# Three single-pass products in place of one two-pass product in the up projection, with new engine orders and PSUM banks

### Which function is being tuned?

```python
for i in range(6):                                   # DEPTH
    x = attn_layer(shift_tokens(x), Wqkv[i], qs[i], ks[i], Wo[i]) + x
    x = ffn_layer(shift_tokens(x), g[i], bln[i], W1[i], b1[i], W2[i], b2[i]) + x

def attn_layer(x, Wqkv, qs, ksc, Wo):                # 16 heads of 64, windows of 32
    q, k, v = split(x @ Wqkv, 3)                     # Wqkv is 128 x 3072
    q = rotary(l2norm(q) * qs, scale)
    k = rotary(l2norm(k) * ksc, 1 / scale)
    return local_attention(q, k, v) @ Wo             # each window sees itself and the one before

def ffn_layer(x, g, bln, W1, b1, W2, b2):
    xn = layernorm(x) * g + bln
    a, gate = split(xn @ W1 + b1, 2)                 # W1 is 128 x 682: the up projection
    return a * gelu(gate) @ W2 + b2
```

### What was edited?

The up projection becomes three fp32r products on a split input (`xg_hi`, `xg_lo`) and a split weight (`w1_hi`, `w1_lo`). The split weight has one buffer instead of two; W1 now arrives in the first 682 columns of the staging tile `w_new`, which it shares with Wqkv, and ScalarE and VectorE split it once a layer (GpSimd for layer 0). ScalarE computes the affine form of the normalised input twice, VectorE subtracts once. The orders of all five streams, the offsets of pieces to iterations, the banks, and the place and offset of the alignment of TensorE's instructions are new. Constants and weights:

```diff
-WLOADS = 7
+WLOADS = 6
 WCH = QKV // CH
 MASKED = -1.0e30
-DEEP = 5
-BLOCK, SLOT = 256, 92
-SPLIT_FROM = 2
+DEEP = 7
+BLOCK = 256
+SPLIT_FROM = 1
 PARTS = ((0, 1), (1, 3), (3, SEQS))
-QK_BANK, T_BANK = (1, 3, 0, 7, 4, 2, 4, 0), (3, 4, 7, 2, 1, 6, 3, 6)
-V_BANK, P_BANK, O_BANK = (5, 1, 1, 1), (4, 5, 4, 3), (6, 5, 2, 0)
-S_BANK, W_BANK, H_BANK = ((6, 2), (6, 7)), (5, 2), (0, 3, 5)
-XIN_BANK, N_BANK, D_BANK = 3, 0, 2
-LAST_N2, LAST_SC = (2, 7), (3, 7)
+QK_BANK, T_BANK = (2, 1, 2, 5, 1, 2, 5, 7), (0, 0, 7, 3, 6, 5, 4, 7)
+V_BANK, P_BANK, O_BANK = (3, 6, 5, 0), (4, 6, 7, 4), (2, 6, 7, 4)
+S_BANK, W_BANK, H_BANK = ((6, 3), (3, 1)), (3, 5), (6, 7, 4)
+XIN_BANK, N_BANK, D_BANK = 0, 4, 0
+LAST_N2, LAST_SC = (3, 7), (1, 4)
...
-                elif part == 2:
-                    sp.dma_start(w_1[:, p * 2 * HID:(p + 1) * 2 * HID], W1[l * P:(l + 1) * P, :]).then_inc(s_w, 16)
-                elif part < 6:
-                    j = part - 3
+                elif part < 5:
+                    j = part - 2
...
             def qkv_weights(l, c):
                 sp.wait_ge(s_wl, max(0, (l - 1) * WCH + c + 1))
+                if c < 2 and l != 2:
+                    sp.wait_ge(s_upl, max(0, l - 1) if l > 1 else l)
                 w = slice(c * CH, (c + 1) * CH)
                 sp.dma_start(w_new[:, w], Wqkv[l * P:(l + 1) * P, w]).then_inc(s_wq[c], 16)
+
+            def up_weights(l):
+
+                if l < DEPTH - 1:
+                    sp.wait_ge(s_wl, (l + 1) * WCH + 2 if l else 2)
+                else:
+                    sp.wait_ge(s_upl, l)
+                sp.dma_start(w_new[:, 0:2 * HID], W1[l * P:(l + 1) * P, :]).then_inc(s_up, 16)
```

ScalarE and VectorE:

```diff
+            def split_up(l):
+                act.wait_ge(s_up, 16 * (l + 1))
+                for j in range(HCH):
+                    act.wait_ge(s_hid[j], l * SEQS)
+                a.activation(w1_hi[:, :], w_new[:, 0:2 * HID], ACT.Copy).then_inc(s_uph, 1)
+
+            def up_hi(n):
+
+                if n % SEQS == SEQS - 1 and layer(n) < DEPTH - 1:
+                    split_up(layer(n) + 1)
+
...
-                a.activation(xg[:, :], bank[N_BANK][:, 0:LEN], ACT.Identity, bias=shift[:, l:l + 1],
-                             scale=gain[:, l:l + 1]).then_inc(s_xg, 1)
+                a.activation(xg_hi[:, :], bank[N_BANK][:, 0:LEN], ACT.Identity, bias=shift[:, l:l + 1],
+                             scale=gain[:, l:l + 1]).then_inc(s_xgh, 1)
+
+            def affine2(n):
+                l = layer(n)
+                act.wait_ge(s_xnt, done(n))
+                a.activation(bank[N_BANK][:, LEN:2 * LEN], bank[N_BANK][:, 0:LEN], ACT.Identity, bias=shift[:, l:l + 1],
+                             scale=gain[:, l:l + 1]).then_inc(s_xgf, 1)
 
             def gelu(n, j):
...
 
+            def xg_lo_part(n):
+                dve.wait_ge(s_xgh, done(n))
+                dve.wait_ge(s_xgf, done(n))
+                d.tensor_tensor(xg_lo[:, :], bank[N_BANK][:, LEN:2 * LEN], xg_hi[:, :].bitcast(F32), ALU.subtract)\
+                 .then_inc(s_xg, 1)
+
+            def up_lo(n):
+
+                if n % SEQS == SEQS - 1 and layer(n) < DEPTH - 1:
+                    dve.wait_ge(s_uph, layer(n) + 2)
+                    d.tensor_tensor(w1_lo[:, :], w_new[:, 0:2 * HID], w1_hi[:, :].bitcast(F32), ALU.subtract)\
+                     .then_inc(s_upl, 1)
```

TensorE:

```diff
 
-            def align_block():
-
-                t.addr_align(BLOCK, offset=SLOT, max_nops=0)
+            def align_block(slot):
...
             def hidden(n, j):
 
                 pe.wait_ge(s_xg, done(n))
+                if n % SEQS == 0:
+                    pe.wait_ge(s_upl, layer(n) + 1)
                 for half in range(2):
-                    w = (par(n) * 2 + half) * HID + j * P
-                    last = mm(bank[H_BANK[j]][0:width(j), half * LEN:(half + 1) * LEN], w_1[:, w:w + width(j)], xg[:, :])
+                    w = slice(half * HID + j * P, half * HID + j * P + width(j))
+                    o = bank[H_BANK[j]][0:width(j), half * LEN:(half + 1) * LEN]
+                    mm(o, w1_hi[:, w], xg_hi[:, :], stop=False)
+                    mm(o, w1_lo[:, w], xg_hi[:, :], start=False, stop=False)
+                    last = mm(o, w1_hi[:, w], xg_lo[:, :], start=False)
                 last.then_inc(s_hid[j], 1)
```

More of the change, by code:

```diff
@@ L213, in program @@
         s_xnt = sem("s_xnt")
+        s_xgh = sem("s_xgh")
+        s_xgf = sem("s_xgf")
         s_xg = sem("s_xg")
+        s_up = sem("s_up")
+        s_uph = sem("s_uph")
+        s_upl = sem("s_upl")
         s_hid = sems("s_hid", HCH)
@@ L322, in _ @@
                     weights(l, part)
-            for c in range(WCH):
+            up_weights(0)
+            for c in (2, 3, 4, 5, 0, 1):
                 qkv_weights(1, c)
@@ L369, in later_weights @@
                     sp.wait_ge(s_xready, n)
-                for part in ((0,), (1,), (2,), (3, 4), (5, 6), (), (), ())[k]:
+                for part in ((0,), (1,), (2, 3), (4, 5), (), (), (), ())[k]:
                     weights(l, part)
             def later_qkv(n):
[L375 to L379, removed]
+                l, k = n // SEQS, n % SEQS
+                if k == 2 and l > 0:
+                    up_weights(l)
+                for c in ((), (), (), (2,), (3,), (4,), (5, 0), (1,))[k]:
+                    if l + 2 < DEPTH:
+                        qkv_weights(l + 2, c)
+            sp.wait_ge(s_zero, 3)
             def iteration(n):
+                if live(n - 4):
+                    copy_v1(n - 4)
+                if live(n - 5):
+                    load_xs(n - 5)
                 if live(n):
                     load_x(n)
-                if live(n - 2):
-                    copy_v1(n - 2)
                 if live(n - 3):
[L387 to L393, removed]
+                    later_qkv(n - 3)
+                if live(n - 7):
+                    later_weights(n - 7)
+                if live(n - 3):
+                    copy_v0(n - 3)
             def store(n):
@@ L440, in _ @@
                                            rb[:, k, T, :].unsqueeze(1).to_broadcast([P, DEPTH, DH]), ALU.mult)
-            last.then_inc(s_rbase, 1)
+            last.then_inc(s_zero, 1)
             def split_lo(l, c):
@@ L536, in iteration @@
                 if live(n - 1):
-                    scale(n - 1, 4)
-                    scale(n - 1, 6)
+                    scale(n - 1, 7)
+                    scale(n - 1, 5)
+                if live(n):
+                    add(n, 1)
+                if live(n - 1):
+                    scale(n - 1, 6)
+                    scale(n - 1, 4)
+                    next_lo(n - 1)
+                if live(n):
+                    add(n, 2)
+                if live(n - 1):
+                    divide(n - 1, 0)
+                if live(n):
+                    add(n, 3)
             for n in range(STEPS + DEEP):
@@ L611, in _ @@
                     split_hi(0, s)
+                if s == WCH:
+                    split_up(0)
             act.wait_ge(s_late, 16 * NLATE)
-            act.wait_ge(s_zero, 2)
+            act.wait_ge(s_zero, 3)
             def exp_and_log():
@@ L716, in iteration @@
             def iteration(n):
+                if live(n - 2):
+                    take_qk(n - 2, 2)
+                if live(n - 1):
+                    next_hi(n - 1)
+                if live(n - 2):
+                    take_qk(n - 2, 1)
+                    take_qk(n - 2, 3)
+                if live(n - 1):
+                    square(n - 1, 2)
                 if live(n - 3):
+                    take_p(n - 3, 2)
                     take_p(n - 3, 3)
                 if live(n - 2):
[L720 to L727, removed]
+                    copy_v(n - 2, 2)
                 if live(n - 3):
                     take_o(n - 3, 2)
+                    take_o(n - 3, 3)
+                if live(n - 2):
+                    exps(n - 2, 0)
                 if live(n - 1):
-                    guard(n - 1, 0)
+                    square(n - 1, 3)
+                if live(n - 2):
+                    exps(n - 2, 1)
+                if live(n - 1):
                     square(n - 1, 4)
@@ L757, in iteration @@
                 if live(n - 2):
-                    exps(n - 2, 2)
-                    take_p(n - 2, 1)
+                    take_p(n - 2, 0)
                 if live(n - 1):
                     square(n - 1, 6)
+                if live(n - 2):
+                    take_p(n - 2, 1)
+                if live(n - 5):
+                    gelu(n - 5, 2)
+                    exp_and_log()
+                if live(n - 2):
+                    exps(n - 2, 2)
+                if live(n - 5):
+                    up_hi(n - 5)
+                if live(n - 2):
+                    take_o(n - 2, 0)
+                    take_o(n - 2, 1)
+                if live(n - 1):
                     square(n - 1, 7)
@@ L767, in iteration @@
                     exps(n - 2, 3)
-                    take_o(n - 2, 0)
```

(152 more changed lines are left out.)

207 lines of the change are left out of this document (54 added, 153 removed).

### Where does the old version spend its time?

How to read it: one execution, slowest core, us unless ns; L and a number is a source line. 1 busy time by engine, 2 the same in 40 slices (tenths; PEclk the granted TensorE clock), 3 DMA queues, 4 the chain that set the end, 5 groups by cost and what they waited for, 6 DMA issues and landing times.

```text
span 1500.0 us, 66306 instructions
## 1 busy us (share of the span) xinstructions
PE 1464.2 (98%) x26320; PEld 1280.8 (85%) x26320; DVE 1310.1 (87%) x2365; ACT 1267.7 (85%) x2551; POOL 1248.7 (83%) x1213
## 2 busy tenths in 40 slices
PE   6799999999999999999999999999999999999997
PEld 5578888888888888888888888888888888888886
DVE  6799998889889898888898898889898988998974
ACT  4578888889888888888898888888888888888886
POOL 5489988888888888888888888888888888888781
PEclk9899999999999999999999999999999999999999
DMA  6012212111212111121211121211112121112111
GB/s 185 22 46 60 59 46 57 43 49 42 59 49 79 52 47 43 54 63 52 70 41 50 43 70 49 69 45 50 47 40 55 52 54 38 49 35 52 38 49 39
DMA packets 96184, 80.28 MB, mean 54 GB/s; under 512 B 66282, under 2 KB 79598, under 8 KB 95854
## 3 DMA queue, kind: packets, MB, share of 16 engines
q1 hardware_dynamic: 94990, 75.34, 18.8%
q10 hardware_dynamic: 864, 0.26, 0.1%
HBM read 17.91 MB, written 1.05 MB: 13 GB/s over the span
## 4 chain that ended last, share of the span: by engine, by line
PE 93%; issue 2%; DVE 2%; POOL 1%; ACT 1%; DMA 0%; ACTq 0%; DVEq 0%; POOLq 0%
PE bank L1065 74%; PE bank L1179 11%; PE bank L1217 6%; PE bank L1251 1%; PE bank L1149 1%; DMA rot<-in_b_v 0%; POOL rot L459 0%; DVE parts L891 0%; DVE newton L910 0%; DVE s L937 0%; DVE n L901 0%; DVE am L825 0%; POOL w_lo L446 0%; ACTq L550 0%; ACT rot L576 0%
## 5 line engine op out<-in xcount | busy, mean ns | idle before, releaser
L459 POOL TENSOR_TENSOR rot<-parts 128x512 f32<-128x512 f32 x384 | 493.3, 1285 | 120.4 <-DVE parts L891 120.3
L891 DVE TENSOR_TENSOR parts<-bank,rtab 128x1024 f32<-128x1024 f32 x384 | 459.8, 1208 | 0.4 <-POOL rot L459 0.3
L470 POOL TENSOR_TENSOR rot<-rot,rnorm 128x512 f32<-128x512 f32 x384 | 391.1, 1046 | 10.0 <-DVE rnorm L917 10.0
L901 DVE TENSOR_REDUCE n<-sq 128x8 f32<-128x512 f32 x384 | 257.7, 671 | 33.0 <-ACT sq L627 33.0
L689 ACT ACTIVATE pz<-bank 64x512 f32<-64x512 f32 x384 | 226.1, 589 | 61.4 <-PE bank L1217 59.1
L1065 PE MATMUL bank<-w_hi,x_hi 128*128 128x512 f32 x576 | 263.8, 458 | 4.6 <-DVE parts L891 3.6
L476 POOL TENSOR_TENSOR es<-es,r 128x512 f32<-128x512 f32 x192 | 202.6, 1055 | 75.2 <-DVE r L943 75.2
L627 ACT ACTIVATE sq<-bank 128x512 f32<-128x512 f32 x384 | 230.4, 601 | 28.0 <-DVE n L901 22.0
L1065 PE MATMUL bank<-w_hi,x_lo 128*128 128x512 f32 x576 | 229.5, 398 | 0.0
L1065 PE MATMUL bank<-w_lo,x_hi 128*128 128x512 f32 x576 | 229.1, 398 | 0.0
L1179 PE MATMUL bank<-ident,rot 128*128 128x128 f32 x1536 | 203.1, 275 | 5.0 <-POOL rot L470 2.4
(11 more groups left out here) (86 smaller groups left out, 2660.4 us busy)
## 6 DMA issues: line engine op xcount, KB each, us to landing
vb<-v SPq DMA_DIRECT2D x96, 384.0 KB, 3.8
w_new<-in_Wqkv SPq DMA_DIRECT2D x36, 256.0 KB, 4.2
vb<-v SPq DMA_DIRECT2D x48, 128.0 KB, 3.4
w_o<-in_Wo SPq DMA_DIRECT2D x12, 256.0 KB
xin<-x_tok SPq DMA_DIRECT2D x48, 64.0 KB, 2.1
xs<-x_tok SPq DMA_DIRECT2D x48, 64.0 KB, 2.0
xin<-x_tok SPq DMA_DIRECT2D x48, 56.0 KB, 2.7
xs<-x_tok SPq DMA_DIRECT2D x48, 56.0 KB, 2.0
```

The source lines that it names most:

```text
L459: g.tensor_tensor(rot[:, i * CH:(i + 1) * CH].rearrange(halves, z=2, c=HD), parts[:, b:b + CH].rearrange(halves, z=2, c=HD), parts[:, b + ...
L470: g.tensor_tensor(c, c, over(r, CHH, DH), ALU.mult).then_inc(s_sc[i], 1)
L891: d.tensor_tensor(parts[:, b:b + 2 * CH].rearrange("p (w h c) -> p w h c", w=2, c=DH), heads(bank[QK_BANK[i]][:, :]).unsqueeze(1).to_broad ...
L901: d.tensor_reduce(n2[:, T * 2 * HEADS + m * CHH:T * 2 * HEADS + (m + 1) * CHH], heads(sq[:, b:b + CH]), op=ALU.add, axis=AX.X).then_inc(s_ ...
```

### How fast was the old version?

| what | value |
|---|---|
| median of 3 runs | 1501.88 us (1501.49 to 1501.92) |
| span of the profiled execution | 1500.0 us |
| PE busy | 1464.2 us |
| PEld (weight loads, overlap PE) busy | 1280.8 us |
| DVE busy | 1310.1 us |
| ACT busy | 1267.7 us |
| POOL busy | 1248.7 us |
| granted TensorE clock | 1.00 from 300 us to 1440 us |

### Faster or slower?

New time over old: 0.9969, so close to no change.

The changed kernel takes 1496.76 us (median of 6 runs, 1495.85 to 1498.28) where the kernel before takes 1501.9 us beside it: a ratio of 0.9969, 95% interval 0.9958 to 0.9981. It is 5 us faster, a quarter of what was forecast.

What follows compares the result with a forecast made beforehand. TensorE was taken to set the time, busy 1464.2 of 1500.0 us. From 1501.9, minus 23 for the products plus 3 in the drain made 1482, less about 1 for closed gaps: 1481 us, range 1466 to 1496.

Steps and rivals of the forecast that it cites:

- the saving of the products: Up projection on TensorE: eighteen short fp32r records replace twelve fp32 records, saving likeliest 0.48 us a step, 23 us over 48.
- the weight loads stay hidden: Up projection on TensorE: weight loads add no time, as output projection pairs of load and matmul take 0.112 us each.
- 3 us in the drain: Drain: the longer path to the affine result costs perhaps 1 us in each of the last three steps.
- 1 us of gaps closed: TensorE stream: the new order closes small gaps, taking about 1 us off 1482.
- the splits of W1 hidden: Layer borders: splits come once a layer, about half an iteration ahead of use, and should cost nothing.
- dense runs: Scores followed at once by two values pieces: could make TensorE wait 0.65 us a step, giving 1512 us; slower 0.10.
- The estimates of the other engines: Added activation and subtraction, 0.5 us each a step: ScalarE comes to 1292 us, VectorE 1334, both below TensorE's 1440 or so.

### Why was the prediction right and wrong?

**The direction and the saving of the products were right.** The forecast said that fp32r records of 256 columns would stand 0.11 to 0.13 us apart, against 0.216 us for a plain fp32 record, and save 23 us. They stand 0.12 us apart. With one fp32 product put back into the changed kernel in place of the three, up projection and the transposes between took 0.45 us more a step, 21.5 us in all. That the weight loads stay hidden held too.

**The size was wrong: 1481 us forecast, 1496.8 measured, outside the range of 1466 to 1496.** The step that failed is the sum: it took the saving of one stage as what the kernel keeps, and put everything else that the change touches at nothing, but for 3 us in the drain and 1 us of gaps closed. Above all it called the splits of W1 hidden (they cost 6.4 us) and counted nothing for matmuls elsewhere that become slower without any wait for another engine (7.5 us). Four things took from the saving:

- *The scores, 7.5 us.* The forecast named dense runs only as a way to the slower side, and looked at scores followed by values; that place has no wait. The second scores piece went from 1.62 to 1.86 us, with halts inside that wait for no semaphore. With one fp32 product in place of the three ahead of it, it took 1.70 us; with 0.78 us of wide matmuls moved in between, 1.65 to 1.73. So the piece is longer when the short, quick records of the up projection run right ahead of it, which takes back 0.16 us of every 0.45 that they save. They are not the only condition: with the alignment offset of TensorE's instructions at 140 in place of 8 and the three products kept, the piece took 1.69 us. That TensorE is short of instructions there fits all of this, but is not shown, and the other 0.08 us of the 0.24 was not settled.
- *The layer borders, 6.4 us.* "Splits hidden" was said because they come half an iteration ahead of their use. But the wait is not for the split: VectorE runs in order, the 1.22 us subtraction pushes a residual addition back, and that frees the bank that TensorE writes next. Five steps are 1.3 us longer than the others. With the subtraction cut to two columns, from 1.22 to 0.50 us, the wait fell by 0.70 us and the kernel to 1493.7.
- *The drain, 4.8 us in place of 3.* TensorE waits 4.08 us in one piece for the last normalised input, and behind it runs 5.2 us at a granted clock of 0.50, 1.2 GHz. At that level a 256-column record stands 0.21 us from the next and not 0.12; for the 12 down records and the first ten up records there, that makes about 2 us, an estimate. The longer path through a second activation and a subtraction, which the forecast counted, is not what delayed the end: in the last step it runs beside a down projection that TensorE has still to do. The input takes 8.0 us from its load to TensorE in both kernels; the new order leaves a ready down projection behind that wait where the old one ran it ahead. No run moved it back.
- *The start, 2.5 us, which was left out.* The first layer's input transposes begin at 53.8 us in place of 51.3 in the profiled executions (53.0 to 53.9 over all traces with the new order). Its cause stays open.

Against that, the first eight steps gained 5.1 us where their share of the plain saving is 2.6, and the new order apart from the products gained some 0.05 us a step, about 1 us more than the forecast had for closed gaps. The cause of neither was looked for. Together: 1481 + 7.5 + 6.4 + 1.8 (drain) + 2.5 (start) + 1.5 (products 21.5, not 23) - 2.5 - 1 = 1497 us. The sum was made afterwards from the traces; its terms for the products, the scores and the layer borders rest on runs, the others only on the comparison of two traces. The estimates of the other engines were off too: VectorE became busy for 1348.3 us and not 1334, ScalarE for 1275.3 and not 1292.

**The main cause of the measured outcome** is that the three fp32r products pay 13.8 us net and not 23 (1510.5 us with a single fp32 product in the same orders, 1496.8 with the three; about 2 of the 13.8 us are three halts of that run by its own instruction layout), and that what came with them (the split work, the new orders and banks, the single weight buffer) costs about 8 to 9 us (1510.5 against 1502.2 before). Of that, the wait at the layer borders is 6.4 us. What is left is 5 us.

**The alignment of TensorE's instructions was passed over in the forecast**, and can be worth more than everything else in the change. With the offset at 140 in place of 8 the kernel took 1579.9 us, at 30 it took 1506.3. The halts lie at one place modulo 256 of the instruction stream, and end 2.2 to 3.1 us after a 16,384-byte instruction transfer starts. With the offset at 8 the 256 records ahead of that place take 4.8 us or more, with 140 they take 1.8 us, and that keeps the changed kernel clear of the halts. No trace of either kernel has one between 300 and 1390 us, so they are no part of the 5 us.

**What stays open:** how TensorE's supply of instructions works inside a block. The first halt of the scores comes at about the 122nd record with offsets 8, 30 and 140 alike and later with the fp32 product ahead, so it is not at a border; the second, of 0.10 us, is gone with offset 140. Both facts are measured, but no run tells a filling rate from a depth. The offset of the kernel before (92) was not varied, so how near either kernel is to its best layout is not known.

### What carries over to other kernels?

When one engine is busy for 98%, the saving of a stage is real, but count what follows it: an in-order engine at 90% can pass on an added instruction where a bank hangs on it, even when the result of that instruction is needed much later. Here 0.72 us less on VectorE gave 0.70 us back on TensorE. After replacing few long matmuls by more short ones, look at the densest piece behind them; here it took 1.86 us in place of 1.62. Where a kernel waits once for a long time in its drain, see whether work that is ready stands behind the wait. In an unrolled TensorE stream, compare two or three alignment offsets, and look for halts that wait for nothing and recur at one place modulo 256; in this kernel they came where the transfer had started less than 2.2 to 3.1 us before.

### What did the runs show of the hardware that was not expected?

- TensorE halts for 1.1 to 2.3 us, with no semaphore, when it passes 256 matmuls and loads in 1.8 us: the transfer of the next instructions starts 0.6 us or more after the place 256 records earlier, and the halt ends 2.2 to 3.1 us after that start. With 4.8 us for the 256 records no step halted. One offset moved the kernel by 83 us.
- Halts of 0.06 to 0.12 us with no semaphore occur inside a run of 272 tiny matmuls and loads when many short matmuls ran ahead of it (1.86 against 1.62 us for the piece). By the Trainium skill, page "TensorE: Matmul & The Clock Gate", the table of specifications at its head, the engine's queue is 64 deep. The runs show a dependence on what ran before, but not that depth.
- VectorE took 0.50 us to subtract two columns of 128 partitions here, and 1.22 us for 682. (The subtraction of 256 columns with one input in PSUM took 0.42 us, so the 0.50 us is no pure matter of size.)
- The granted clock of TensorE fell from 1.00 to 0.50 behind one idle stretch of 4.08 us in the drain (0.81 in the mean of that stretch), and was 0.98 in the mean of the last 7 us.
